# A scan's bias, added by TensorE into PSUM instead of by VectorE; local attention's clears moved to the front

### Which function is being tuned?

```python
# local attention (2 layers, 8 heads, window 128), per layer
q = l2norm(q) * qs; k = l2norm(k) * ksc; q, k = rotary_xpos(q, k)
o = local_attention(q, k, v)          # each window sees itself and the one before
x = x + o @ wo

# the scan: 64 steps of 16 tokens, 8 sequences, 2 heads of 128
def step(carry, inp):
    W1c, b1c = carry
    xq, xk, xv, et = inp
    Z1 = xk @ W1c + b1c
    grad = _ln_fused_l2_bwd(Z1, xv - xk, gw, gb)
    Attn = jnp.tril(xq @ jnp.swapaxes(xk, -1, -2))
    b1_bar = b1c - jnp.tril(et) @ grad
    Z1_bar = xq @ W1c - et * Attn @ grad + b1_bar
    last_eta = et[:, :, -1, :, None]
    W1n = W1c - jnp.swapaxes(last_eta * xk, -1, -2) @ grad
    b1n = b1c - (last_eta * grad).sum(-2, keepdims=True)
    return ((W1n, b1n), xq + _ln(Z1_bar, gw, gb))
```

### Which lines change?

In local attention GpSimd waits for the previous stage's stores and clears the next stage's tiles ahead of its own work. In the scan VectorE's addition of the bias and the tile `z` are gone. TensorE multiplies the identity with the bias tile and adds that to `k_ps`: in the first step behind the products of the keys, after that in front of the wait for the gradient. Moments, scaling and centring read `k_ps`; the products of the next step wait for the centring (`zc_done`) before they overwrite it. The numbers of `d` shift by one, as a step has 9 counted VectorE operations.

```diff
-            def clear_next(t, k, p):
-                if isinstance(t, int) and t == 1:
-                    before.finish(pool)
-                    after.clear(pool)
-
-            pipelined(pool, NT, [(norm_p(1), 2), (lengths(1), 0), (lengths(0), 0), (norm_p(0), 1), (clear_next, 0)])
+            before.finish(pool)
+            after.clear(pool)
+            pipelined(pool, NT, [(norm_p(1), 2), (lengths(1), 0), (lengths(0), 0), (norm_p(0), 1)])
...
-OPS = 10
+OPS = 9
...
                     if not early(u, 1):
-                        pe.wait_ge(d[h], u * OPS - OPS + 1)
+                        pe.wait_ge(zc_done[h], u)
...
                                                kqp[p % 2][:, h * 4 + q, half * 32:half * 32 + 32], ws[h][:, SQ * q + half],
-                                               start=(half == 0), stop=(early(u, 1) and half == SQ - 1))
+                                               start=(half == 0), stop=False)
                         if early(u, 1):
-                            mm.then_inc(z_mm[h], 1)
+                            pe.matmul(k_ps[h][:], idf[:], bs[0][h][:], start=False, stop=True).then_inc(z_mm[h], 1)
...
                     last = isinstance(t, int) and t == NS - 1
+                    if not last:
+                        if not early(t, 1):
+                            pe.wait_ge(b_done[h], t)
+                        pe.matmul(k_ps[h][:], idf[:], bs[p % 2][h][:], start=False, stop=False)
                     pe.wait_ge(d[h], t * OPS + OPS)
...
-                    act.wait_ge(d[h], t * OPS + 3)
-                    act.activation(zc[h][:], z[h][:], ACT.Identity, bias=mv[h][:, 0:1], scale=-1.0
+                    act.wait_ge(d[h], t * OPS + 4)
+                    act.activation(zc[h][:], k_ps[h][:], ACT.Identity, bias=mv[h][:, 0:1], scale=-1.0
...
-            def add_b(h, t, k, p):
-                ve.wait_ge(z_mm[h], t + 1)
-                if not early(t, 2):
-                    ve.wait_ge(b_done[h], t - 1)
-                if not early(t, 1):
-                    ve.wait_ge(d[h], t * OPS)
-                ve.sem_inc(passed, 1)
-                ve.tensor_tensor(z[h][:], k_ps[h][:], bs[0 if early(t, 1) else 1 - p % 2][h][:], ALU.add).then_inc(d[h], 1)
-
-            def moments(h, t, k, p):
-                ve.wait_ge(d[h], t * OPS + 1)
-                ve.bn_stats(stats[h][:], z[h][:]).then_inc(d[h], 1)
+            def moments(h, t, k, p):
+                ve.wait_ge(z_mm[h], t + 1)
+                ve.bn_stats(stats[h][:], k_ps[h][:]).then_inc(d[h], 1)
...
-                ve.scalar_tensor_tensor(out=g2[h][:], in0=z[h][:], scalar=mv[h][:, 0:1], in1=gain2[:, h],
+                ve.scalar_tensor_tensor(out=g2[h][:], in0=k_ps[h][:], scalar=mv[h][:, 0:1], in1=gain2[:, h],
...
-            pipelined(ve, NU, [(at(error, 1), 2), (at(add_b, 0), 1), (at(alignment, 1), 2), (at(moments, 0), 1),
-                               (at(factor, 1), 2), (at(gather, 0), 1), (at(variance, 0), 1), (at(direction, 1), 2),
-                               (at(scaled, 0), 1), (at(gradient, 1), 2),
-                               (at(error, 0), 1), (at(add_b, 1), 1), (at(alignment, 0), 1), (at(moments, 1), 1),
-                               (at(factor, 0), 1), (at(gather, 1), 1), (at(variance, 1), 1), (at(direction, 0), 1),
-                               (at(scaled, 1), 1), (at(gradient, 0), 1)], peel=1, lead=LEAD, unroll=RING)
+            pipelined(ve, NU, [(at(error, 1), 2), (at(moments, 0), 1), (at(alignment, 1), 2), (at(gather, 0), 1),
+                               (at(factor, 1), 2), (at(variance, 0), 1), (at(direction, 1), 2), (at(scaled, 0), 1),
+                               (at(gradient, 1), 2),
+                               (at(error, 0), 1), (at(moments, 1), 1), (at(alignment, 0), 1), (at(gather, 1), 1),
+                               (at(factor, 0), 1), (at(variance, 1), 1), (at(direction, 0), 1), (at(scaled, 1), 1),
+                               (at(gradient, 0), 1)], peel=1, lead=LEAD, unroll=RING)
```

More of the change, by code:

```diff
@@ L2090, in ttt_scan @@
     bs = [[st.sb(f"bs{i}{h}", [P, P]) for h in range(HC)] for i in range(2)]
-    z, zc, g2, gy, junk, gw, grad = ([st.sb(f"{s}{h}", [P, P]) for h in range(HC)]
-                                     for s in ("z", "zc", "g2", "gy", "junk", "gw", "grad"))
+    zc, g2, gy, junk, gw, grad = ([st.sb(f"{s}{h}", [P, P]) for h in range(HC)]
+                                     for s in ("zc", "g2", "gy", "junk", "gw", "grad"))
     stats = [st.sb(f"stats{h}", [P, 6]) for h in range(HC)]
@@ L2346, in fn @@
                         return
-                    pool.wait_ge(d[h], t * OPS + 4)
+                    pool.wait_ge(d[h], t * OPS + 3)
                     pool.tensor_tensor(rstd[h][:], var[h][:], power[:], ALU.pow).then_inc(rstd_done[h], 1)
@@ L2360, in fn @@
                         return
-                    pool.wait_ge(d[h], t * OPS + 6)
+                    pool.wait_ge(d[h], t * OPS + 5)
                     pool.tensor_tensor(mean1[h][:], s1[h][:], share[:], ALU.mult).then_inc(mean_done[h], 1)
@@ L2398, in _, with gather @@
             ve.tensor_scalar(spread[:], spread[:], idx[:, TM - 1:TM], None, ALU.mult).then_inc(prep, 1)
-            def add_b(h, t, k, p):
+            def moments(h, t, k, p):
                 ve.wait_ge(z_mm[h], t + 1)
-                if not early(t, 2):
-                    ve.wait_ge(b_done[h], t - 1)
-                if not early(t, 1):
-                    ve.wait_ge(d[h], t * OPS)
-                ve.sem_inc(passed, 1)
-                ve.tensor_tensor(z[h][:], k_ps[h][:], bs[0 if early(t, 1) else 1 - p % 2][h][:], ALU.add).then_inc(d[h], 1)
-            def moments(h, t, k, p):
+                ve.bn_stats(stats[h][:], k_ps[h][:]).then_inc(d[h], 1)
+            def gather(h, t, k, p):
                 ve.wait_ge(d[h], t * OPS + 1)
-                ve.bn_stats(stats[h][:], z[h][:]).then_inc(d[h], 1)
-            def gather(h, t, k, p):
-                ve.wait_ge(d[h], t * OPS + 2)
                 ve.sem_inc(passed, 1)
@@ L2418, in variance @@
             def variance(h, t, k, p):
-                ve.wait_ge(d[h], t * OPS + 3)
+                ve.wait_ge(d[h], t * OPS + 2)
                 ve.tensor_scalar(var[h][:], mv[h][:, 1:2], TTT_EPS, None, ALU.add).then_inc(d[h], 1)
             def scaled(h, t, k, p):
-                ve.scalar_tensor_tensor(out=g2[h][:], in0=z[h][:], scalar=mv[h][:, 0:1], in1=gain2[:, h],
+                ve.scalar_tensor_tensor(out=g2[h][:], in0=k_ps[h][:], scalar=mv[h][:, 0:1], in1=gain2[:, h],
                                         op0=ALU.subtract, op1=ALU.mult).then_inc(d[h], 1)
@@ L2428, in error @@
                 ve.wait_ge(rec_in[p], k * 16 + 16)
-                ve.wait_ge(d[h], t * OPS + 5)
+                ve.wait_ge(d[h], t * OPS + 4)
                 ve.sem_inc(passed, 1)
@@ L2436, in alignment @@
                 ve.wait_ge(zc_done[h], t + 1)
-                ve.wait_ge(d[h], t * OPS + 6)
+                ve.wait_ge(d[h], t * OPS + 5)
                 ve.sem_inc(passed, 1)
@@ L2443, in factor @@
                 ve.wait_ge(rates_done[h], t * 2 + 1)
-                ve.wait_ge(d[h], t * OPS + 7)
+                ve.wait_ge(d[h], t * OPS + 6)
                 ve.tensor_tensor(q2[h][:], s2[h][:], rr[h][:], ALU.mult).then_inc(d[h], 1)
             def direction(h, t, k, p):
-                ve.wait_ge(d[h], t * OPS + 8)
+                ve.wait_ge(d[h], t * OPS + 7)
                 ve.scalar_tensor_tensor(out=gw[h][:], in0=zc[h][:], scalar=q2[h][:], in1=gy[h][:], op0=ALU.mult,
@@ L2456, in gradient @@
                     ve.wait_ge(w_mm[h], t)
-                ve.wait_ge(d[h], t * OPS + 9)
+                ve.wait_ge(d[h], t * OPS + 8)
                 ve.sem_inc(passed, 1)
```

### What did one profiled run look like?

How to read it: one execution, slowest core, us unless ns; L and a number is a source line. 1 busy time by engine, 2 the same in 40 slices (tenths; PEclk the granted TensorE clock), 3 DMA queues, 4 the chain that set the end, 5 groups by cost and what they waited for, 6 DMA issues and landing times. The chain is left out here.

```text
span 5864.8 us, 122136 instructions
## 1 busy us (share of the span) xinstructions
PE 5543.9 (95%) x34096; PEld 3142.2 (54%) x34096; DVE 3877.8 (66%) x9466; ACT 3170.2 (54%) x7351; POOL 2024.8 (35%) x2383
## 2 busy tenths in 40 slices
PE   9899999999987999999999899999999999888687
PEld 5222332223224666666555466666655556666566
DVE  7888888888846666666233466666634444488687
ACT  2277777777753666666111266666611122277576
POOL 2000000000014666666111266666522200066686
PEclk9799999999998999999999999999999999999888
DMA  7666655566534000101211101000122137655332
GB/s 221 141 82 84 85 81 77 81 86 84 80 88 152 30 29 29 32 29 32 82 54 46 39 29 31 30 29 29 38 86 72 61 109 239 223 184 172 120 106 77
DMA packets 510993, 495.21 MB, mean 84 GB/s; under 512 B 110784, under 2 KB 415264, under 8 KB 510880
## 3 DMA queue, kind: packets, MB, share of 16 engines
q1 hardware_dynamic: 510880, 493.87, 35.3%
HBM read 323.98 MB, written 168.39 MB: 84 GB/s over the span
## 5 line engine op out<-in xcount | busy, mean ns | idle before, releaser
L581 DVE TENSOR_REDUCE co_neg_max<-co_row_ps 128x1 f32<-128x1024 f32 x1024 | 1215.9, 1217 | 189.6 <-PE co_row_ps L466 187.8
L541 ACT ACTIVATE co_probs<-co_col_ps 128x512 f32<-128x512 f32 x2048 | 1117.8, 598 | 361.3 <-PE co_col_ps L483 334.8
L483 PE MATMUL co_col_ps<-co_q,co_k 99*128 99x512 bf16 x2048 | 706.4, 382 | 9.4 <-ACT co_probs L541 6.6
L1223 POOL TENSOR_TENSOR wa_probs<-wa_probs,wa_recip 128x512 f32<-128x512 f32 x512 | 521.4, 1039 | 459.9 <-DVE wa_recip L1269 459.9
L466 PE MATMUL co_row_ps<-co_k,co_q 96*128 96x512 bf16 x2048 | 632.3, 391 | 13.2 <-DVE co_idb L575 6.4
L1257 DVE CUSTOM_DVE_ANT_0 wa_sim<-wa_s_ps,wa_mask 128x256 f32<-128x256 f32 x1024 | 375.8, 414 | 397.1 <-PE wa_s_ps L1088 363.3
L1149 ACT ACTIVATE wa_probs<-wa_sim,wa_low 128x256 f32<-128x256 f32 x1024 | 510.3, 500 | 194.9 <-DVE wa_low L1257 194.9
L494 PE MATMUL co_o_ps<-co_probs,co_v 128*32 128x512 f32 x4096 | 545.5, 605 | 3.4 <-ACT co_probs L541 1.8
L483 PEld LDWEIGHTS co_col_ps<-co_q,co_k 99*128 99x128 bf16 x2048 | 195.3, 96 | 656.3 <-ACT co_probs L541 481.2
L565 POOL COPY co_v<-co_dense 128x512 f32<-128x512 f32 x32 | 19.6, 614 | 1428.7 <-DMA co_dense<-values 1428.7
L1660 DVE SCALAR_TENSOR_TENSOR gf_hg<-gf_a_ps,gf_bias,gf_ge 128x512 f32<-128x512 f32 x160 | 120.2, 751 | 580.7 <-PE gf_a_ps L1512 580.7
(11 more groups left out here) (239 smaller groups left out, 10049.8 us busy)
## 6 DMA issues: line engine op xcount, KB each, us to landing
co_q<-qk_parts SPq DMA_DIRECT2D x384, 128.0 KB, 8.5
co_k<-qk_parts SPq DMA_DIRECT2D x384, 128.0 KB, 11.2
ts_rc<-rec SPq DMA_DIRECT2D x63, 641.0 KB, 4.2
qk_parts<-pj_split SPq DMA_DIRECT2D x48, 512.0 KB, 4.2
rec<-tp_recs SPq DMA_DIRECT2D x16, 1028.0 KB, 5.5
wa_xr<-x SPq DMA_DIRECT2D x128, 128.0 KB, 2.0
x<-wa_out SPq DMA_DIRECT2D x128, 128.0 KB, 1.9
gf_x<-x SPq DMA_DIRECT2D x64, 256.0 KB, 3.4
```

What stands on the lines that cost most here:

```text
L483: pe.matmul(col_ps[pos % 3][:], k2[p][0:K2, h, kt * P:(kt + 1) * P], q2[p][0:K2, h, qc * CH:(qc + 1) * CH], start=True, stop=True).then_in ...
L541: act.activation(probs[m % 4][:, h], col_ps[place(m, h) % 3][:], ACT.Exp, scale=float(EA) ** -0.5).then_inc(col_read, 1)
L581: ve.tensor_reduce(neg_max[p][:, u:u + 1], row_ps[u % 2][:].rearrange("r a n -> r (a n)"), AXX, ALU.max, negate=True).then_inc(maxed, 1)
L1223: pool.tensor_tensor(part, part, recip[:, 2 * g:2 * g + 2].rearrange("r (h e) -> r h e", e=1).to_broadcast([P, 2, 2 * WIN]), ALU.mult).the ...
```

### How fast was the old version?

| what | value |
|---|---|
| time, median of 3 (lowest to highest) | 5874.53 us (5865.55 to 5879.39) |
| the profiled execution's own time | 5866.69 us |
| its span | 5864.8 us |
| TensorE busy | 5543.9 us, 95% |
| VectorE busy | 3877.8 us, 66% |
| ScalarE busy | 3170.2 us, 54% |
| GpSimd busy | 2024.8 us, 35% |
| the scan's bias additions (L2407), 128 of them, start | 5114.0 to 5501.8 us |

### What happened to the run time?

New time over old: 0.991, so faster.

The changed kernel takes 5817.93 us (median of 5 runs, 5814.98 to 5824.23) against 5874.53 us before: 56.6 us less, a ratio of 0.991 with a 95% interval of 0.9897 to 0.9923. The profiled execution took 5817.93 us, its span is 5816.1 us.

A forecast was written before the change was run, and what follows sets the result against it. The prediction took the scan to be bound by the loop from VectorE to TensorE and back; of at most 28 us it counted 0.16 us a half, 128 x 0.16 = 20 us, with nothing for the clears: 5854 us, range 5838 to 5874.

The forecast's parts named there:

- The loop from VectorE to TensorE and back: Scan: VectorE's gradient, TensorE's product, bias addition, rest of VectorE's list to the next gradient; claimed to bound, 3.06 us a half.
- Taking the addition out: Scan, VectorE's bias addition: removing it was claimed to shorten the loop by 0.22 us a half, at most 28 us.
- The bias product costs TensorE 0.23 us a half: Scan, TensorE before the gradient wait: added product about fills the idle time left, late in some halves; net gain 0.16 us.
- The clears are short and bring nothing: Local attention, GpSimd: memsets of at most about 0.3 us each, once a stage, claimed to change nothing.
- The strongest way to a slower kernel: Scan: late bias product delays the gradient's product by 0.49 us; each half grows 0.23 us, about 5904 us; slower given 0.09.

### Why was the prediction too small?

The kernel got 56.6 us faster (5874.53 to 5817.93 us). The prediction was 5854 us, 20 us less, all of it from the scan. The main cause of the outcome is the scan, which took 37.8 us less between its first and last moments (388.3 to 350.5 us): without the addition and the waits in front of it, the loop through VectorE got at least 0.47 us a half shorter, and TensorE's list, with the bias product in it, now sets a half of 2.76 us, where it was 3.06 us. The earlier clears brought some 13 us. The 6 us that are left lie within the spread of the runs.

- *The loop from VectorE to TensorE and back bounds the scan before the change, and TensorE has room.* Right. Without waits, TensorE's list of a half was 2.54 us long (from the gradient's product at 5309.41 to the last products' start at 5311.39, and 0.56 us for these, as the changed kernel's trace has it), and a half took 3.06 us on average.
- *Taking the addition out shortens that loop by 0.22 us a half, 28 us at most.* This is the term that was mis-sized. With the addition gone and no bias product on TensorE, the scan took 329.1 us: 59.2 us less, 0.47 us a half. That is the least that the loop lost, as 57 of 93 of these halves took 2.52 to 2.55 us and so were already as short as TensorE's list. The 0.22 us were read as the distance from the addition to VectorE's next instruction, so what stood ahead of the addition was not counted: with only the order of its waits changed, the wait for the product last, the old kernel's scan took 365.3 us, 23.0 us less or 0.18 us a half. The change removes those waits along with the addition. By subtraction the other 36.2 us (0.29 us a half) are the addition and the new order of VectorE's list, in which the alignment stands between the moments and the gathering that waits for them, and the factor between the gathering and the variance; these two were not tried apart. The traces allow an estimate. Before, VectorE sat idle for 2.5 us ahead of the gathering and 1.7 us ahead of the variance in 49 halves, 0.09 us a half; without the bias product it did so at neither (from 5250 to 5400 us: busy us, mean ns, idle us before; first the kernel before, then the one without the product):

```profile
L2416 DVE BATCH_NORM_AGGREGATE ts_mv<-ts_stats 128x2 f32<-128x6 f32 x50 | 9.1, 182 | 2.5
L2420 DVE TENSOR_SCALAR ts_var<-ts_mv 128x1 f32<-128x1 f32 x50 | 7.7, 153 | 1.7
...
L2404 DVE BATCH_NORM_AGGREGATE ts_mv<-ts_stats 128x2 f32<-128x6 f32 x59 | 10.3, 175 | 0.0
L2408 DVE TENSOR_SCALAR ts_var<-ts_mv 128x1 f32<-128x1 f32 x58 | 8.2, 142 | 0.0
```

That leaves an estimated 0.20 us a half for the addition itself, close to the 0.22 us that were counted. What the prediction lacked is the waits in front of it and the new order.

- *The bias product costs TensorE 0.23 us a half, in front of the gradient, and in some halves TensorE will be late.* Right in size, too mild in kind: TensorE is late in all halves but one, as in the changed kernel's scan the weight load of the gradient's product waited for the gradient once. Without the product the scan took 21.4 us less than the changed kernel, with it twice 26.2 us more (0.21 us a half), and an addition of 0.29 us put back on VectorE cost 1.7 us. The changed kernel's half is TensorE's list, 2.54 + 0.22 = 2.76 us, and 3.06 - 2.76 = 0.30 us a half over 127 halves is 38 us, the 37.8 us measured. From the trace of before alone, this way of working would have given some 29 us: its record of the last products is 0.62 us long, so the list comes to 2.60 + 0.23 = 2.83 us, 0.23 us less than 3.06 us. That is nearer than 20 us and still short, since those products pass on after 0.56 us.
- *The clears are short and bring nothing.* Wrong: a clear of 0.3 us was costed by its own time, and who waits for it was not asked. The next stage's weight loads wait for it in the DMA queue, and local attention's next inputs stand behind them: in the second of the two layers the queue issued nothing for 25.3 us, and TensorE waited 6.47 us for an input. With the clears moved alone the kernel took 5856.69 us against 5870.18 us; with the clear left late and only the queue's wait for it taken out in one of the two layers, that layer's local attention took 929.7 us, as with the early clear, where it had been 936.9 us.
- *The strongest way to a slower kernel, a bias product that begins late and holds the gradient's product for its full 0.49 us.* It does hold it, but the gradient's product starts 0.32 us behind the start of the bias product (5291.12 to 5291.44), not 0.49 us, and the loop had lost at least 0.47 us.

One reading to beware of: in the kernel without the bias product, the trace calls TensorE busy for 149.48 of 150 us,

```profile
5250.00:5400.00 150.00, 149.48 (x3145) 122.19 (x3148) 132.11 (x644) 121.36 (x409) 122.10 (x352) 1.00 0.66 204
```

(length, then busy time and instructions of TensorE, its weight loads, VectorE, ScalarE and GpSimd, granted clock, DMA share, GB/s) and yet its weight load for the gradient's product waited for VectorE 43 times in that stretch:

```profile
PEld ts_k_ps L2258 <- DVE ts_grad L2447: 9.9, 43, 0.3
```

(us in all, times, longest us.) That wait is no clean sign either. In the changed kernel, where TensorE's list is the limit, the weight load in the same place, now the bias product's, sat idle for 10.7 us in the like stretch, with no releaser that the profile shows:

```profile
PEld ts_k_ps L2257 <- issue: 10.7, 54, 0.2
```

The Trainium skill says in "Perfetto Trace Analysis", section "Tensor Engine Instruction (MATMUL, LD_WEIGHTS)", that the end of a matmul in a profile is estimated and not observed. This trace agrees: 36 of 93 halves between 5180 and 5420 us took 2.61 to 2.64 us where TensorE's own list is 2.54 us, and the busy time shows next to nothing of it. What told whether TensorE was the limit were the changed kernel with the product doubled (26.2 us more) and with an addition put back on VectorE (1.7 us more), not the busy time.

### What carries over to other kernels?

When work moves from a bounding loop to another engine, add up that engine's list without its waits and with the new work, and compare it with the shortened loop: the longer of the two is the new period. Count the waits and increments ahead of the removed instruction as part of what the loop loses. Put the wait that is met last at the end, next to the instruction. Before a small operation is called free, look for who waits on its semaphore, the DMA queues first: here a wait in one held back every load behind it.

### What did the runs show of the hardware?

- Two waits that were already met and one increment, behind the wait that came last, delayed a VectorE instruction by 0.16 us on average (it started 0.66 to 0.75 us, mean 0.70, after the start of the product that it waits for, and mostly 0.52 to 0.53 us, mean 0.54, with that wait put last; the scan got 0.18 us a half shorter).
- Reading PSUM in place of SBUF left VectorE's scaled error at 345 ns and made ScalarE's centring 30 ns shorter (433 to 403 ns, the medians). VectorE's moments went from 284 to 299 ns, but took 288 ns with an addition right in front of them, so the 15 ns are not shown to be PSUM's.
- A two-pass product of 128x128 f32 added to a TensorE list that had no gap cost 0.21 us of time, though its own record is 0.39 to 0.49 us long.
